# Maxima of the second stage: from TensorE products to the bias of ScalarE's exponentials

**Profiler page.** One profiled execution on the slowest core, in us unless ns is written; L12 is line 12 of the kernel. 1 busy time (PEld: TensorE's weight loads), 2 busy tenths in 40 slices (PEclk: granted clock), 3 DMA queues, 4 the chain that ended last, 5 costly groups with the idle time before them and its releaser, 6 DMA issues.

```text
span 595.0 us, 17582 instructions; the slowest of 8 cores (592.8 to 595.0 us)
## 1 busy us (share of the span) xinstructions
PE 557.0 (94%) x6677; PEld 465.0 (78%) x6707; DVE 492.8 (83%) x734; ACT 421.7 (71%) x732; POOL 457.1 (77%) x216
## 2 busy tenths in 40 slices
PE   5967999999999999999999999999999999999886
PEld 2755778788888788888788888788888788888765
DVE  0898898898998888998898998898998897999454
ACT  3635778767698867788867698867788867688541
POOL 8598998887888886888887888887888887765601
PEclk9999999999999999999999999999999999999998
DMA  7424344244334244334244334244333223223200
GB/s 219 127 86 115 92 104 99 69 121 113 86 100 114 59 118 116 87 98 114 62 119 116 87 95 109 70 117 116 87 98 83 60 63 80 64 65 79 65 10 22
DMA packets 34590, 55.09 MB, mean 93 GB/s; under 512 B 9806, under 2 KB 14156, under 8 KB 34508
## 3 DMA queue, kind: packets, MB, share of 16 engines
q1 hardware_dynamic: 30570, 50.18, 32.9%
q10 hardware_dynamic: 3938, 3.78, 2.2%
HBM read 22.14 MB, written 0.33 MB: 38 GB/s over the span
## 4 chain that ended last, share of the span: by engine, by line
PE 68%; DVE 11%; issue 7%; POOL 5%; ACT 5%; SPq 2%; DMA 1%; ACTq 0%; DVEq 0%; POOLq 0%
PE ps L640 13%; PE ps L707 8%; PE ps L737 8%; PE ps L728 7%; PE ps L661 4%; PE ps L663 4%; PE ps L662 4%; PE ps L783 3%; PE ps L772 2%; PE ps L774 2%; PE ps L773 2%; PE ps L718 2%; PE ps L696 2%; SPq L423 2%; ACT kpad L1068 2%
## 5 line engine op out<-in xcount | busy, mean ns | idle before, releaser
L1327 DVE TENSOR_TENSOR turn<-ps,rot 128x2048 f32<-128x2048 f32 x60 | 137.4, 2290 | 8.0 <-ACT sq L1045 6.0
L473 POOL TENSOR_TENSOR rn<-ss,half 128x16 f32<-128x16 f32 x30 | 87.3, 2910 | 39.3 <-DVE ss L1357 39.2
L486 POOL TENSOR_TENSOR turn<-turn 128x1024 f32<-128x1024 f32 x30 | 71.4, 2380 | 25.4 <-DVE turn L1327 25.4
L478 POOL TENSOR_TENSOR rn<-ss,half 128x16 f32<-128x16 f32 x30 | 88.0, 2933 | 3.3 <-DVE ss L1361 3.3
L482 POOL TENSOR_TENSOR turn<-turn 128x1024 f32<-128x1024 f32 x30 | 72.6, 2419 | 18.8 <-DVE turn L1327 18.6
L1068 ACT COPY kpad<-ps 64x512 f32<-64x512 f32 x120 | 69.5, 580 | 4.7 <-PE ps L640 2.5
L640 PE MATMUL ps<-ident,turn 128*128 128x128 f32 x480 | 67.1, 278 | 4.8 <-DVE on L1286 1.2
L640 PEld LDWEIGHTS ps<-ident,turn 128*128 128x128 f32 x480 | 52.9, 141 | 20.0 <-issue 8.3
L491 POOL TENSOR_TENSOR turn<-turn,rn 128x1024 f32<-128x1024 f32 x30 | 57.2, 1908 | 3.4
L728 PEld LDWEIGHTS ps<-vbd,pT 128*32 128x32 f32 x1920 | 50.6, 110 | 11.3 <-issue 11.3
L728 PE MATMUL ps<-vbd,pT 128*32 128x128 f32 x1920 | 58.6, 274 | 0.8 <-DVE ysh L1425 0.8
(11 more groups left out here) (134 smaller groups left out, 1343.4 us busy)
## 6 DMA issues: line engine op xcount, KB each, us to landing
vbd<-vsb SPq DMA_DIRECT2D x480, 64.0 KB, 2.0
raw<-in_wqkv SPq DMA_DIRECT2D x18, 512.0 KB, 4.1
rot<-in_rot SPq DMA_DIRECT2D x6, 640.0 KB, 4.6
wo<-in_wo ACTq DMA_DIRECT2D x5, 512.0 KB, 3.4
raw<-in_w SPq DMA_DIRECT2D x6, 341.0 KB, 3.3
qk_sc<-in_qk_sc SPq DMA_DIRECT2D x6, 128.0 KB, 4.7
w<-in_w ACTq DMA_DIRECT2D x5, 128.0 KB
turn<-in_xT SPq DMA_DIRECT2D x1, 512.0 KB, 4.2
```

Of the source, the lines that this page charges most:

```text
L473: nc.gpsimd.tensor_tensor(rn[:, T % 2, 1, :], ss[:, T % 2, 1, :], half[:, :], ALU.pow).then_inc(k_norm, 1)
L478: nc.gpsimd.tensor_tensor(rn[:, T % 2, 0, :], ss[:, T % 2, 0, :], half[:, :], ALU.pow).then_inc(q_norm, 1)
L486: nc.gpsimd.tensor_tensor(by_half(t1[:, 0, :]), by_half(t1[:, 0, :]), by_half(t2[:, 0, :])[:, :, ::-1, :], ALU.add).then_inc(q_added, 1)
L1327: nc.vector.tensor_tensor(turn2[:, g, :, :].rearrange("p c (h d) -> p c h d", d=DH), src, table, ALU.mult).then_inc(done, 1)
```

**Starting point.**

| what | value |
|---|---|
| median of three runs | 597.3 us (596.89 to 597.89) |
| profiled execution, its own time | 596.85 us |
| its span (core 4, the slowest) | 595.0 us; all cores 592.8 to 595.0 us |
| granted TensorE clock | 0.997 to 0.999 on all cores |
| TensorE matmuls busy | 557.0 us (94%) |
| TensorE weight loads busy | 465.0 us (78%) |
| DVE busy | 492.8 us (83%) |
| ACT busy | 421.7 us (71%), 732 instructions |
| POOL busy | 457.1 us (77%) |
| share of the chain that ended last | PE 68%, DVE 11%, issue 7%, POOL 5%, ACT 5% |

**Task.**

```python
def local_attention(q, k, v):              # 16 heads of 64, windows of 32 tokens
    ...
    sim = jnp.einsum('bhwie,bhwje->bhwij', bq, bk2) * QK_SCALE    # 32 queries x 64 keys
    sim = jnp.where(mask, -jnp.finfo(sim.dtype).max, sim)
    attn = jax.nn.softmax(sim, -1)
    out = jnp.einsum('bhwij,bhwje->bhwie', attn, bv2)
    ...
for i in range(DEPTH):                     # 6 layers, x of 1024 x 128 per sequence
    x = attn_layer(shift_tokens(x), Wqkv[i], q_scale[i], k_scale[i], Wo[i]) + x
    x = ffn_layer(shift_tokens(x), ln_g[i], ln_b[i], W1[i], b1[i], W2[i], b2[i]) + x
```

**Modification.** The products `lower` and the rounded identity that they needed are gone. `exps` waits for the maxima themselves and makes eight exponentials a bank, one a head of 64 columns, each with that head's negated maximum as its bias; the last one signals. The maxima are kept as float32. `top` gets a wait that guards the buffer of maxima, which exponentials of two tiles ago read. In all four engines' lists the pieces of a step stand in another order, some in another step.

```diff
-        identr = sb("identr", [P, P], F32R)
-        nmax = sb("nmax", [P, 2, HEADS], F32R)
+        nmax = sb("nmax", [P, 2, HEADS])
...
-                def lower(T, j):
-
-                    if T == 0:
-                        pe.wait_ge(identr_ready, 1)
-                    pe.wait_ge(top_ready[j], T + 1)
-                    top = nmax[:, T % 2, HALF * j:HALF * (j + 1)]
-                    nc.tensor.matmul(ps[:, 4 + j, :], identr[:, :], per_head(top, HALF), start=False, stop=True,
-                                     skip_group_check=True).then_inc(lowered, 1)
...
-                def round_identity():
-                    act.wait_ge(scores_loaded, SCORES_LOADED)
-                    nc.scalar.copy(identr[:, :], ident[:, :]).then_inc(identr_ready, 1)
...
                     after(act, den_ready, T)
                     after(act, turned["p"], 2 * T)
-                    act.wait_ge(lowered, 2 * T + j + 1)
                     act.wait_ge(s1_pv, TILES)
-                    nc.scalar.activation(prob[:, j * 512:(j + 1) * 512], ps[:, 4 + j, :], ACT.Exp).then_inc(exp_done, 1)
+                    act.wait_ge(top_ready[j], T + 1)
+                    for i in range(HALF):
+                        o, head = i * 2 * WIN, j * HALF + i
+                        last = nc.scalar.activation(prob[:, j * 512 + o:j * 512 + o + 2 * WIN], ps[:, 4 + j, o:o + 2 * WIN], ACT.Exp,
+                                                    bias=nmax[:, T % 2, head:head + 1])
+                    last.then_inc(exp_done, 1)
...
                     dve.wait_ge(s_done, 2 * T + h + 1)
+                    after(dve, exp_done, 2 * (T - 2) + h + 1)
                     nc.vector.tensor_reduce(nmax[:, T % 2, HALF * h:HALF * (h + 1)], by_head(ps[:, 4 + h, :]), AX.X, ALU.max,
                                             negate=True).then_inc(top_ready[h], 1)
...
@@ the list of TensorE, of the steady pieces those that moved furthest @@
-                    at_chunk(s - 50, variance)
+                    at_third(s - 50, project_k)
...
-                    at_tile(s - 51, lower, 0)
...
-                    at_tile(s - 51, lower, 1)
+                    at_next(s - 50, values, 1)
+                    at_chunk(s - 49, variance)
...
@@ the list of ACT @@
-                    at_tile(s - 57, exps, 1)
...
+                    at_tile(s - 56, exps, 0)
...
+                    at_tile(s - 56, exps, 1)
```

More of the change, by code:

```diff
@@ L174, in build @@
         v_moved, k_carried = sem("v_moved"), sem("k_carried")
-        s_done, lowered, exp_done = (sem(n) for n in ("s_done", "lowered", "exp_done"))
-        identr_ready = sem("identr_ready")
+        s_done, exp_done = (sem(n) for n in ("s_done", "exp_done"))
         den_ready, rden_ready, pv_done, on_ready = (sem(n) for n in ("den_ready", "rden_ready", "pv_done", "on_ready"))
@@ L505, in _ @@
                 for s in STEPS:
-                    at_chunk(s - 104, deviation)
+                    at_weights(s - 106, split_weights, W1_PIECE)
                     if s == 137:
                         deviation(16)
+                    at_next(s - 105, norm_k)
                     if s == -1:
@@ L519, in _ @@
                         norm_k(LAST)
+                    at_chunk(s - 104, deviation)
+                    at_next(s - 105, norm_q)
                     if s == 134:
@@ L523, in _ @@
                         keep(1)
+                    at_next(s - 105, scale_q)
                     if s == -2:
                         deviation_1(1)
-                    at_next(s - 105, norm_q)
                     if s == -2:
                         keep(0)
+                    at_chunk(s - 188, last_deviation)
+                    at_weights(s - 104, split_weights, V_PIECE)
                     if s == -2:
                         split_weights(0, W1_PIECE)
+                    at_weights(s - 105, split_weights, K_PIECE)
                     if s == -3:
@@ L534, in _ @@
                         split_weights(0, V_PIECE)
-                    at_weights(s - 104, split_weights, V_PIECE)
+                    at_next(s - 104, add_k)
                     if s == 3:
                         keep(4)
+                    at_weights(s - 105, split_weights, Q_PIECE)
                     if s == -1:
                         add_q(0)
-                    at_next(s - 105, scale_q)
                     if s == 0:
@@ L544, in _ @@
                         norm_q(0)
-                    at_weights(s - 105, split_weights, K_PIECE)
                     if s == -2:
                         norm_k(0)
-                    at_next(s - 104, add_k)
+                    at_next(s - 104, add_q)
                     if s == 1:
@@ L805, in _ @@
                         first_scores(0)
-                    at_chunk(s - 50, variance)
+                    at_third(s - 50, project_k)
                     if s == 79:
                         project_k(LAST)
+                    at_tile(s - 52, turn_p, 0)
                     if s == -1:
@@ L812, in _ @@
                         turn_probs(4)
-                    at_third(s - 50, project_k)
-                    if s == 81:
-                        lower(LAST, 1)
+                    at_tile(s - 52, turn_p, 1)
                     if s == -2:
@@ L829, in _ @@
                         turn_probs(3)
+                    at_third(s - 50, project_q, 0)
                     if s == -1:
@@ L860, in _ @@
                         down(17)
-                    at_next(s - 51, turn_k, 1)
+                    at_next(s - 51, turn_k, 0)
                     if s == -3:
@@ L867, in _ @@
                         project_k(1)
+                    at_next(s - 51, turn_k, 1)
                     if s == 80:
@@ L875, in _ @@
                         turn_q(LAST, 0)
+                    at_chunk(s - 52, last_turn)
                     if s == 80:
@@ L879, in _ @@
                         turn_x(3)
+                    at_third(s - 50, project_q, 1)
                     if s == -1:
@@ L883, in _ @@
                         weigh(LAST)
+                    at_tile(s - 51, turn_q, 0)
+                    at_chunk(s - 50, up, 0)
+                    at_tile(s - 51, turn_q, 1)
                     if s == 80:
                         masks(LAST)
-                    at_tile(s - 51, turn_q, 0)
-                    at_tile(s - 51, turn_q, 1)
                     if s == 84:
@@ L897, in _ @@
                         up(16, 1)
+                    at_tile(s - 51, masks)
                     if s == -3:
                         turn_probs(1)
+                    at_chunk(s - 50, up, 1)
                     if s == 81:
@@ L905, in _ @@
                         keep_busy(4)
+                    at_tile(s - 52, turn_o, 0)
                     if s == 82:
                         centre(17)
-                    at_chunk(s - 50, up, 0)
-                    at_tile(s - 51, masks)
                     if s == -2:
@@ L919, in _ @@
                         first_scores(3)
-                    at_tile(s - 51, scores, 0)
-                    at_tile(s - 51, scores, 1)
+                    at_tile(s - 52, turn_o, 1)
                     if s == -3:
@@ L927, in _ @@
                         first_values(4)
+                    at_tile(s - 51, scores, 0)
                     if s == 80:
@@ L931, in _ @@
                         variance(17)
-                    at_chunk(s - 50, up, 1)
-                    at_chunk(s - 50, up, 2)
                     if s == 81:
                         turn_o(LAST, 1)
-                    at_chunk(s - 52, last_turn)
+                    at_tile(s - 51, scores, 1)
                     if s == 0:
                         turn_k(0, 0)
-                    at_tile(s - 51, lower, 0)
+                    at_chunk(s - 50, up, 2)
                     if s == -2:
                         first_values(2)
[L942 to L945, removed]
                     if s == 82:
@@ L949, in _ @@
                         spread(17)
+                    at_tile(s - 52, outputs)
                     if s == 82:
@@ L955, in _ @@
                         scores(LAST, 1)
+                    at_chunk(s - 50, down)
                     if s == 83:
@@ L1124, in _ @@
                 for s in STEPS:
-                    at_tile(s - 55, fetch_one_of, 0)
                     if s == 0:
                         fetch(1)
-                    at_next(s - 56, copy_v, 0)
-                    at_tile(s - 58, next_wo)
-                    at_chunk(s - 56, next_ff)
                     if s == -1:
                         square_k(0)
+                    at_weights(s - 55, round_weights, V_PIECE)
+                    at_tile(s - 57, copy_p, 0)
+                    at_tile(s - 57, copy_p, 1)
                     if s == 87:
@@ L1147, in _ @@
                         first_exps(2)
-                    at_chunk(s - 55, gain)
                     if s == 85:
                         copy_k(LAST, 0)
+                    at_third(s - 55, square_k)
                     if s == 87:
```

(101 more changed lines are left out.)

22 lines of the change are left out of this document (removed).

**Estimate beforehand.** The prediction took TensorE to bound the kernel: 597.3 us, less 13.5 us for the removed products, plus 6 us of new TensorE waits, gives about 590 us. It put 580 to 606 us at 8 times in 10.

**Outcome.** Change in run time: +0.49%.

| | before | after |
|---|---|---|
| median | 597.4 us (5 runs) | 600.3 us (599.46 to 600.89, 5 runs) |
| profiled execution, its own time | 596.85 us | 600.74 us |
| its span (slowest core) | 595.0 us | 598.9 us |
| TensorE matmuls busy | 557.0 us | 555.4 us |
| ACT busy | 421.7 us | 485.9 us |

The ratio of after to before is 1.0049, 95% interval 1.0033 to 1.0065: 2.9 us slower. The median before is here that of the five executions measured beside the changed kernel.

A forecast was written before the change was run, and what follows sets the result against it.

The forecast's parts named there:

- At 0.225 us, 60 of them are 13.5 us, nearly all on the path: On TensorE, removing two products for each of 30 tiles was to save nearly all of 13.5 us.
- Eight are 2.5 us where 0.6 us stood: On ACT, eight 64-column exponentials replace one of 512 columns: 2.5 us, or 1.7 us with 0.1 us overlap.
- those waits: TensorE waiting at some tiles as the path from scores to probability transposes grows: 0.2 us a tile, 6 us.
- The new lists I take as neutral.: The changed order of pieces in the engines' lists was taken to cost or gain nothing.
- Of a tile's 16.8 us ACT has 3.8 us free: Steady part, 84.00 us read as five tiles: ACT free 3.8 us a tile, TensorE 0.5 us.
- the 15.2 to 16.8 us that were expected: ACT's work in a tile was to rise from 13.0 us by 2.2 to 3.8 us.
- the premise of three engines at over 90%: TensorE, ACT and DVE, all in order and over 90% busy, were to make TensorE wait at some tiles.
- The slower rival: Eight exponentials at their full 2.5 us: ACT needs 16.8 us a tile, period 17.2 us, about 608 us; chance slower 0.30.

**Why the prediction was wrong.**

It forecast 590 us, faster with a chance of 0.60; the kernel took 600.3 us, 0.5% slower. Its range, 580 to 606 us, held the time; its direction failed.

The main cause of the measured outcome: the products that left TensorE had stood largely in its waits and were worth 1 to 3.7 us, while the exponentials that replaced them cost 15.6 us in the lists of before, of which the new lists win back 9.6 us. The steps were measured one after another: with only the products gone (one exponential a bank, the maximum of the first of its eight heads for all) the kernel took 594.3 us, with the eight exponentials as well 609.9 us, with the new lists as well 600.3 us. These are -3.7, +15.6 and -9.6 us, in sum 2.3 us; the 0.6 us to the measured 2.9 us are mostly the difference of the two medians of the kernel before (597.9 us beside these runs, 597.4 us beside the changed kernel). The shares depend on the order of the steps: from 594.3 us the new lists first cost 3.2 us (597.5 us), and the eight exponentials then 2.8 us. By either way 6.0 us come in for the products' 3.7 us.

- "At 0.225 us, 60 of them are 13.5 us, nearly all on the path, as TensorE hardly idles." This step failed. The chain of waits had shown the products on the path and TensorE busy 98% of the steady part, and both were true. But a busy record doesn't say that the engine would have got on sooner without it. Leaving out the second product of every tile alone, 6.75 us by that sum, gave a ratio of 1.0017 (1.0005 to 1.0029): no gain. At ten of its 25 places in five layers the K projection follows, which waits for DVE's low part of x; the start of the V product before it and that of the projection behind it stayed 0.86 and 0.87 us apart with and without the product. At the other 15 the variance follows, which needs ACT's results; the stretch over it stayed at 12.9 and 13.0 us in sum. TensorE's busy time fell by 3.9 us and its idle time rose by 4.2 us. With both products gone 3.7 us of the 13.5 us came out.
- "Eight are 2.5 us where 0.6 us stood; if neighbours overlap by 0.1 us, as I assume, 1.7 us." This held closely: one takes 334 ns by record, where 314 ns were expected, neighbours overlap by 0.13 us, and a bank takes 1.75 us. The Trainium skill, page "ScalarE: Activation LUTs", section "What ACT_TABLE_LOAD costs", gives an activation with a per-partition bias operand about 280 ns and 0.833 ns a column, an estimate of 333 ns for 64 columns; the trace agrees, with 334 ns.
- "I put those waits at 0.2 us a tile, 6 us." This term was too small for the kernel as it stood. The eight exponentials cost 15.6 us, 0.5 us a tile, in the old lists. Summed over five layers, the distance between the starts of the K projection's last matmul and of the first transpose of the probabilities grew from 5.9 to 14.9 us, and, not thought of, that from the last V product to the centring product of the feed-forward part, whose bank the exponentials must have read, from 8.4 to 13.2 us. In the new lists the exponentials cost 2.8 us.
- "The new lists I take as neutral." Also failed. With neither products nor split exponentials they stand at 597.5 us, where the old lists give 594.3 us; with the products put back at places chosen for that run and the single exponential of before they take 609.4 us, 11.4 us more than before; with the eight exponentials they win 9.6 us. They suit the longer work on ACT and cost without it.
- "Of a tile's 16.8 us ACT has 3.8 us free": the period was misread. Five tiles of a layer take 89.3 us, 17.9 us a tile, so 84 us don't hold five. With the true period ACT had 4.2 us idle a tile before. After the change it was busy 15.9 us a tile, within the 15.2 to 16.8 us that were expected, but of 17.9 us: 89%, and DVE 87%. So the premise of three engines at over 90% didn't hold, and yet TensorE waited more than was forecast.
- The slower rival, ACT full at 2.5 us a bank and 608 us (609 us by its own 0.4 us a tile), didn't happen: ACT still idles 51 us in the five layers. With the same exponentials the cost was 15.6 us in one order and 2.8 us in the other, so it isn't ACT's load that costs, but where in the order the exponentials fall.

Of the 2.9 us, 1.2 us arose in the five layers from the first chunk to the last layer (446.28 to 447.50 us on one core). What arose behind them differs from core to core: 2.5 us on the slowest of the profiled execution, nothing on three others. It goes with stretches of 3.4 us in which TensorE was granted half its clock, two on the slowest core, one on four others and none on these three, at about 1.3 us each; the kernel before had none there. Ahead of the first on the slowest core TensorE had waited 1.3 us for the probabilities and 0.6 us for a rotated projection from DVE; a core with nearly the same two waits (1.3 and 0.5 us) kept its clock, and before they were 0.8 and 0.4 us. What decides it was not shown. With single exponentials in the last two tiles four cores still had such a stretch, and the time was 599.5 us.

**What to carry to other kernels.**

In a software pipeline of in-order lists, an engine at 98% busy can still be paced by the others, as TensorE was here: price a removed instruction by the start-to-start distance of its neighbours and by what its successor waits for next, not by its duration, and leave one out alone to see whether its successor starts sooner. Splitting one instruction into eight small ones made it three times as long here (0.60 to 1.75 us a bank), and the cost landed where another engine waited for the bank or the result, so list every reader and overwriter of the bank that the split instructions read. The new order wasn't neutral: it lost with one exponential a bank and won with eight, so a change of operation and a change of order have to be measured apart and together.

**What the runs showed of the hardware.**

- Back-to-back activations of 64 columns from PSUM with a bias operand start about 0.20 us apart ((1.75 - 0.334) / 7), while each shows 334 ns by record. A single one of 512 columns took 598 ns without the bias operand (the kernel before) and 689 ns with it (the new lists, no products, one exponential a bank).
- The order on one engine alone cost more than any other change measured here: TensorE's list exchanged without the others, with eight exponentials a bank, made the kernel 3.6% slower than with the four old lists (631.7 to 609.9 us).
- A shorter exponential (605 instead of 695 ns, without and with the bias operand) in otherwise the same kernel did not make it faster: ratio 0.9982 (0.997 to 0.9995) beside 0.9938 (0.992 to 0.9955). The five layers of core 1 took 444.1 us (106.27 to 550.39 us) instead of 442.6 us. The two were measured on different chips, each beside the kernel before (597.5 and 597.9 us), and no cause was shown.
- A stretch of 3.4 us at a granted clock of 0.50 in the last 45 us made a core about 1.3 us later. It fell on single cores of a launch, not on all: in the profiled execution of the changed kernel on five of eight, once or twice (42.6 us without one, 43.8 to 43.9 us with one, 45.2 us with two).
